# Two fused cross-attention layers on one core: four layer-1 weight transposes placed between the four chunks of a layer-0 context product

## The chip, the core and the metric

One Trainium2 chip, one of its cores. The metric is device time in microseconds (us) of one execution of the kernel; lower is better. Engines are named as the profile names them: PE (TensorE matmul), PEld (TensorE weight load), DVE (VectorE), ACT (ScalarE), POOL (GpSimd), SP (SyncE). L472 is line 472 of the kernel before.

## What is computed

Two cross-attention layers, batch 8, 256 queries of width 128, 512 context rows of width 64. All data is float32.

```python
# layer 0 (softmax over the 256 queries, axis=1), then layer norm
q = x @ Wq + bq;  k = ctx @ Wk + bk;  v = ctx @ Wv + bv
w = softmax(q @ k.T / sqrt(128), axis=queries)
x = layernorm(w @ v + x) * gamma + beta
# layer 1 (softmax over the 512 context rows), then output product and residual
Q = x @ Wq1 + bq1;  K = ctx @ Wk1 + bk1;  V = ctx @ Wv1 + bv1
a = softmax(Q @ K.T / sqrt(128), axis=context)
out = x + (a @ V) @ Wo + bo
```

## The kernel before

Everything fits on the chip, so the kernel loads all inputs once and then works through the eight batches as a software pipeline. Each engine has one hand-written instruction stream: a loop over a step number i, in which each line issues one stage for batch i minus some lag. The streams are tied together by semaphores only. Every engine executes its stream strictly in the written order, so a wait holds back all that is written after it on that engine.

The stages of one batch b that matter here, in order:

- Layer 0. `mm_s0` (L394, L395) makes the scores, DVE takes the maxima (L687), ACT the exponentials `w0` (L561, L563). POOL scales the context rows by the inverse sums (`ctxz`). `mm_rT` (L472) is the context product: four chunks c of 128 context rows, accumulated into `RT`, which lies in PSUM bank 4 (the same bank as `WT[:, 0]`). Each chunk is one float32 matmul, which the machine executes as two passes, each with its own weight load. The chunks come as two halves, `mm_rT(b, 0)` and `mm_rT(b, 1)`, each of which waits for its half of `ctxz` and `w0`.
- DVE copies `RT` to memory (`copy_rT`, L769). `mm_y` (L484) multiplies by the value weights into `Y`, which lies in PSUM bank 5 (the same bank as `WT[:, 1]`). DVE adds the residual (`add_x`, L714), which reads `Y` and raises `yx_ready`. Then follow the statistics (L702, L705), the norm (L596, L754), transposes of the normed rows (L408) and layer 1's query product (L415).
- Layer 1. `mm_s1` (L423, L424) makes the scores, two halves n of 128 queries; DVE takes the maxima (`max1`, L720), ACT the exponentials `w1` (`exp1`, L581). `mm_w1T(b, n)` (L437) transposes half n of `w1`, four transposes of 128x128 into `WT[:, n]`, one pass each. ACT writes the rounded copy (`round_w1T`, L588), DVE the remainder (`low_w1T`, L733). `mm_r1T` (L460) is the context product of layer 1, ACT copies it (L617), `mm_out` (L496) makes the output, DVE finishes it (`write_out`, L744).

`mm_w1T(b, 1)` writes the bank in which `Y` lies. So before its transposes it waits for the weights of its own batch (`w1_ready[1]`), for the earlier remainder to have left the bank (`w1T_lready[1]`), and for `add_x` of batch b+3 to have read `Y` (`yx_ready`, `min(b + 4, B)`).

In step i PE's order ends: `mm_y(i-2)`, second half of `mm_s0(i)`, `mm_g1(i-4)`, first part of `mm_r1T(i-6)`, then `mm_rT(i-1, 0)`, `mm_rT(i-1, 1)`, `mm_w1T(i-5, 1)`. So in steps 5 to 8 the context product of batches 4 to 7 is directly followed by the transposes of batches 0 to 3; in steps 9 to 12 there is no context product any more and the transposes of batches 4 to 7 stand alone.

On DVE the order around the two products is: ... `low_w1T(.., 0)`, `max0(.., 1)`, `add_x`, `invert_z0`, `low_g1`, `variance`, `repeat_g1`, `copy_rT`, `norm`, `invert_z1`, `max0(.., 0)`, `low_w1T(.., 1)`, ... Within PE's step i, the `add_x` that the transposes wait for is that of batch i-2, and the `copy_rT` that follows the product is that of batch i-1.

Of the kernel before, what the change touches and what calls it, by code (L numbers as in the profile page):

```python
# [30 lines left out]
P = 128  # L31
B, T, E = 8, 256, 128
# [3 lines left out]
NM = M // P  # L36
# [25 lines left out]
def build(nc, xT, xr, ctxT, ctx, packA, packB, wv0, rows, out):  # L62
    es = ExitStack()
    with es:
        def sb(name, shape, dt=F32):
            return es.enter_context(nc.sbuf_tensor(name, shape, dt))

        def ps(name, shape, dt=F32):
            return es.enter_context(nc.psum_tensor(name, shape, dt))

        def sem(name):
            return es.enter_context(nc.semaphore(name))
# [15 lines left out]
        ident = sb("ident", [P, P])  # L88
# [33 lines left out]
        w1 = sb("w1", [P, 2, NT, M])  # L122
# [12 lines left out]
        WT = ps("WT", [P, NT, NM, P])  # L135
# [40 lines left out]
        def two(name):  # L176
            return [sem(f"{name}_{h}") for h in range(2)]
# [6 lines left out]
        s0_mm, nmax0_ready, w0_ready = two("s0_mm"), two("nmax0_ready"), two("w0_ready")  # L184
        rz0_ready, ctxz_ready = two("rz0_ready"), two("ctxz_ready")
        rT_mm, rT_ready, y_mm = two("rT_mm"), sem("rT_ready"), sem("y_mm")
# [8 lines left out]
        w1T_mm, w1T_hready, w1T_lready = two("w1T_mm"), two("w1T_hready"), two("w1T_lready")  # L195
# [136 lines left out]
        def _(pe):  # L332
            t = nc.tensor
# [15 lines left out]
            def prepare_products():  # L349
                pe.wait_ge(pb_in, 16)  # L350
                pe.wait_ge(small_in, 32)
                pe.wait_ge(consts_ready, 2)
                pe.wait_ge(prep_act, 1)
                pe.wait_ge(prep_dve, 2)
                t.matmul(pbq1, pb[:, B_WQ1:B_WQ1 + E], pb[:, B_BETA:B_BETA + 1], start=True, stop=True)
                t.matmul(pW1, pb[:, B_WQT1:B_WQT1 + E], pb[:, B_WKT1:B_WKT1 + R], start=True, stop=True).then_inc(prep_mm, 1)
                t.matmul(pWvo, pb[:, B_WVT1:B_WVT1 + 2 * L], pb[:, B_WO1:B_WO1 + E], start=True, stop=True)
                t.matmul(pgamma, ones[0:1], rows_sb[0:1, E:2 * E], start=True, stop=True)
                t.matmul(pbias, ones[:, :], rows_sb[:, 0:E], start=True, stop=False)
                t.matmul(pbias, pb[:, B_BV1:B_BV1 + P], pb[:, B_WO1:B_WO1 + E], start=False, stop=True).then_inc(prep_mm, 1)  # L360

            def prepare_bias():
                pe.wait_ge(prep_dve, 4)
                t.matmul(pbg1, pb[:, B_WKT1:B_WKT1 + R], bq1b[:, :], start=True, stop=True).then_inc(prep_mm, 1)
# [58 lines left out]
                t.matmul(S1[:, n], g1_hh[:, b % 2, n * P:(n + 1) * P], cT_hl[:, b], start=True, stop=False)  # L423
                t.matmul(S1[:, n], g1_lq[:, b % 2, n * P:(n + 1) * P], cT_h1[:, b], start=False, stop=True).then_inc(s1_mm[n], 1)  # L424

            def mm_w1T(b, n):
                pe.wait_ge(w1_ready[n], b + 1)
                if n == 0:
                    pe.wait_ge(rT_ready, min(b + 5, B))
                if n == 0 and b >= 1:  # L430
                    pe.wait_ge(w1T_lready[0], b)
                if n == 1:
                    pe.wait_ge(yx_ready, min(b + 4, B))
                if n == 1 and b >= 1:
                    pe.wait_ge(w1T_lready[1], b)
                for c in range(NM):
                    last = t.transpose(WT[:, n, c], w1[:, b % 2, n, c * P:(c + 1) * P], ident[:, :])  # L437
                last.then_inc(w1T_mm[n], 1)

            def mm_r1T(b, part):  # L440

# [19 lines left out]
                                    start=(part == 0 and c == 0), stop=(part == 1 and c == NM - 1))  # L461
                last.then_inc(r1T_mm[part], 1)

            def mm_rT(b, h):
                if h == 0 and b >= 5:
                    pe.wait_ge(w1T_lready[0], b - 4)
                if h == 0 and b >= 1:
                    pe.wait_ge(rT_ready, b)
                pe.wait_ge(ctxz_ready[h], b + 1)
                pe.wait_ge(w0_ready[h], b + 1)  # L470
                for c in range(2 * h, 2 * h + 2):
                    last = t.matmul(RT, ctxz[:, b % 2, c], w0[:, b % 2, c], start=(c == 0), stop=(c == NM - 1))  # L472
                last.then_inc(rT_mm[h], 1)

            def mm_y(b):
                pe.wait_ge(rT_ready, b + 1)
# [22 lines left out]
            def if_batch(step, b, *half):  # L499
                if 0 <= b < B:  # L500
                    step(b, *half)
# [6 lines left out]
            for i in range(-1, B + 7):  # L508
                if_batch(mm_s0, i, 0)
                if_batch(mm_r1T, i - 7, 1)  # L510
                if_batch(mm_g0, i + 1)
                if_batch(mm_w1T, i - 6, 0)
                if_batch(mm_s1, i - 5, 1)
                if_batch(mm_ynT, i - 4)
                if_batch(mm_out, i - 7)
                if_batch(mm_s1, i - 5, 0)
                if i == 1:
                    prepare_products()
                if_batch(mm_y, i - 2)
                if_batch(mm_s0, i, 1)  # L520
                if_batch(mm_g1, i - 4)
                if_batch(mm_r1T, i - 6, 0)
                if_batch(mm_rT, i - 1, 0)
                if_batch(mm_rT, i - 1, 1)
                if_batch(mm_w1T, i - 5, 1)
                if i == 2:
                    prepare_bias()

# [326 lines left out]
```

## Time and profile before

| what | value |
|---|---|
| median of 2 runs | 91.73 us (91.39 and 92.08) |
| profiled execution, its own time | 91.23 us |
| its span, first to last instruction | 89.4 us |
| around the span | 1.83 us |
| PE busy | 73.3 us (82%) |
| DVE busy | 64.5 us (72%) |
| ACT busy | 57.9 us (65%) |
| POOL busy | 51.5 us (58%) |
| mean granted TensorE clock | 0.952 of full speed |

The profiled execution is one run of the program under the hardware profiler. Its span leaves out what lies before the first and after the last instruction. A busy share is an average over very different stages: loads and preparation up to about 22 us, a dense middle from about 37 to 62 us, and a thinning tail. Matmuls are pipelined: a row's start is when it begins, its end is modelled, and consecutive matmuls overlap in the rows. How fast they follow one another is read from their starts, or from the chain, which counts only the time that each adds.

### The profile page before, as it was taken

What the parts mean: (1) busy time and instruction counts of PE and PEld (TensorE: products, weight loads), DVE (VectorE), ACT (ScalarE), POOL (GpSimd) and SP (SyncE); (2) the same over time, 40 slices, a digit from 0 to 9 for tenths busy, and PEclk for the clock granted to TensorE, in tenths of its full rate; (3) what the DMA queues carried; (4) which work ended last, traced back from release to release, by engine and by line L of the source; (5) the groups of instructions that cost most, each with busy time, mean ns of one, the idle gap of its engine ahead of it and who ended that gap; (6) DMA issues with size and microseconds to landing.
All of it is one profiled execution on the core that took longest, in us unless ns stands there. A gap on an engine that the chain in (4) does not pass through costs nothing.

```text
span 89.4 us, 1789 instructions
## 1 busy us (share of the span) xinstructions
PE 73.3 (82%) x445; PEld 58.5 (65%) x445; DVE 64.5 (72%) x184; ACT 57.9 (65%) x167; POOL 51.5 (58%) x95
## 2 busy tenths in 40 slices
PE   5987499200999999799999999999989999968530
PEld 3746487000887777587897997877868787857420
DVE  4646526100358889989999999998799999994520
ACT  0644948200174979979999989862968898948010
POOL 6564904036166878699899897884564753632000
PEclk9999999985569999999999999999999999999996
DMA  1889999999994000000630049010010010102101
GB/s 48 272 218 248 236 319 226 163 254 265 230 271 73 7 4 4 0 4 0 75 49 0 0 37 244 12 56 14 0 59 4 0 59 0 59 1 65 59 0 59
DMA packets 8027, 8.26 MB, mean 92 GB/s; under 512 B 3599, under 2 KB 6610, under 8 KB 7826
## 3 DMA queue, kind: packets, MB, share of 16 engines
q1 hardware_dynamic: 4436, 5.63, 25.8%
q0 software_dynamic: 3424, 2.36, 16.1%
q10 hardware_dynamic: 158, 0.16, 0.6%
q8 instruction: 4, 0.07, 0.3%
q14 instruction: 5, 0.04, 0.2%
HBM read 7.10 MB, written 1.05 MB: 91 GB/s over the span
## 4 chain that ended last, share of the span: by engine, by line
PE 60%; DMA 18%; issue 6%; ACT 5%; DVE 3%; SPq 2%; POOL 2%; DVEq 1%
DMA cT_hl<-in_ctxT 13%; PE WT L472 12%; PE bank L460 9%; PE WT L437 8%; DMA ctxT_sb<-in_ctxT 5%; PE bank L496 5%; PE S L423 5%; PE S L394 4%; PE S L424 4%; PE WT L484 3%; PE S L395 3%; PE bank L415 3%; PE bank L372 2%; DVE o_sb L744 2%; PE bank L408 2%
## 5 line engine op out<-in xcount | busy, mean ns | idle before, releaser
L687 DVE TENSOR_REDUCE nmax<-S 128x2 f32<-128x512 f32 x16 | 10.9, 684 | 7.9 <-PE S L395 7.7
L394 PE MATMUL S<-g_hh,cT_hl 128*128 128x256 f32 x32 | 10.6, 351 | 6.8 <-DMA cT_hl<-in_ctxT 6.0
L472 PE MATMUL WT<-w,ctxz 128*65 128x256 f32 x64 | 15.5, 385 | 0.1
L236 POOL TENSOR_TENSOR cT_hl<-ctxT_sb,cT_h 64x512 fp32r<-64x512 f32 x8 | 10.5, 1316 | 7.4 <-DMA cT_h<-in_ctxT 4.5
L553 ACT ACTIVATE g_hh<-bank,bg_high,high_g 97x256 fp32r<-97x256 f32 x8 | 4.5, 568 | 13.4 <-PE bank L372 13.4
L581 ACT ACTIVATE w<-S,nmax 128x512 f32<-128x512 f32 x16 | 11.1, 693 | 1.8 <-DVE nmax L720 1.7
L394 PEld LDWEIGHTS S<-g_hh,cT_hl 128*128 128x128 f32 x32 | 6.6, 206 | 8.1 <-issue 6.9
L472 PEld LDWEIGHTS WT<-w,ctxz 128*65 128x65 f32 x64 | 8.8, 141 | 4.5 <-DVE w1T_l L733 0.3
L733 DVE TENSOR_TENSOR w1T_l<-WT,w1T_h 128x512 fp32r<-128x512 f32 x16 | 10.9, 680 | 1.1 <-ACT w1T_h L588 1.1
L588 ACT ACTIVATE w1T_h<-WT 128x512 fp32r<-128x512 f32 x16 | 9.6, 598 | 2.8 <-PE WT L437 2.5
L720 DVE TENSOR_REDUCE nmax<-S 128x1 f32<-128x512 f32 x16 | 10.9, 684 | 0.5 <-PE S L424 0.4
L254 POOL TENSOR_TENSOR ctxz<-ctx_sb,rz 128x130 f32<-128x130 f32 x16 | 6.5, 405 | 8.0 <-DVE rz L694 7.6
L283 POOL TENSOR_TENSOR x1b<-x1g,bias_bc 128x256 f32<-128x256 f32 x8 | 5.9, 735 | 7.6 <-DVE o_sb L744 7.3
L437 PE MATMUL WT<-ident,w 128*128 128x128 f32 x64 | 9.6, 272 | 0.5 <-issue 0.5
L395 PE MATMUL S<-g_lq,cT_h 97*128 97x256 f32 x32 | 9.0, 299 | 0.0
L561 ACT ACTIVATE w<-S,nmax 128x256 f32<-128x256 f32 x16 | 7.6, 474 | 1.5 <-DVE nmax L687 1.4
L437 PEld LDWEIGHTS WT<-ident,w 128*128 128x128 f32 x64 | 7.5, 140 | 1.4 <-issue 0.6
L423 PE MATMUL S<-cT_hl,g_hh 128*128 128x512 f32 x16 | 7.7, 481 | 0.5 <-ACT bias_bc L543 0.5
L460 PE MATMUL bank<-w1T_h,c_hl 128*128 128x256 f32 x32 | 6.1, 313 | 1.9 <-DVE o_sb L744 1.7
L563 ACT ACTIVATE w<-S,nmax 128x256 f32<-128x256 f32 x16 | 7.6, 473 | 0.0
L338 PE MATMUL S<-warm 128*128 128x256 bf16 x27 | 5.2, 354 | 2.4 <-ACT w L563 1.4
L744 DVE SCALAR_TENSOR_TENSOR o_sb<-bank,rz,x1b 128x128 f32<-128x128 f32 x16 | 4.9, 346 | 3.3 <-PE bank L496 3.1
(92 smaller groups left out, 181.1 us busy)
## 6 DMA issues: line engine op xcount, KB each, us to landing
out<-o_sb SPq DMA_DIRECT2D x8, 128.0 KB, 1.8
ctx_sb<-in_ctx SPq DMA_DIRECT2D x1, 520.0 KB, 16.2
xT_sb<-in_xT SPq DMA_DIRECT2D x1, 512.0 KB, 11.3
ctxT_sb<-in_ctxT SPq DMA_DIRECT2D x1, 512.0 KB, 13.0
x_sb<-in_xr SPq DMA_DIRECT2D x1, 512.0 KB, 19.3
cT_h<-in_ctxT POOLq DMA_DIRECT2D x1, 512.0 KB, 11.0
cT_hl<-in_ctxT POOLq DMA_DIRECT2D x1, 512.0 KB, 10.5
c_hl<-in_ctx POOLq DMA_DIRECT2D x1, 512.0 KB, 5.8
```

Of the source, the lines that this page charges most:

```text
L236: pool.tensor_tensor(cT_hl[0:L, b], ctxT_sb[0:L, b * M:(b + 1) * M], cT_h1[0:L, b].bitcast(F32), ALU.subtract).then_inc(cT_ready, 1)
L394: t.matmul(S0[:, c], cT_hl[:, b, c * P:(c + 1) * P], g0_hh[:, b % 2], start=True, stop=False)
L395: last = t.matmul(S0[:, c], cT_h1[:, b, c * P:(c + 1) * P], g0_lq[:, b % 2], start=False, stop=True)
L423: t.matmul(S1[:, n], g1_hh[:, b % 2, n * P:(n + 1) * P], cT_hl[:, b], start=True, stop=False)
L437: last = t.transpose(WT[:, n, c], w1[:, b % 2, n, c * P:(c + 1) * P], ident[:, :])
L460: last = t.matmul(R1T, c_hl[:, b, c], (w1T_h, w1T_l)[part][:, b % 2, c], start=(part == 0 and c == 0), stop=(part == 1 and c == NM - 1))
L472: last = t.matmul(RT, ctxz[:, b % 2, c], w0[:, b % 2, c], start=(c == 0), stop=(c == NM - 1))
L581: a.activation(w1[:, b % 2, n], S1[:, n], ACT.Exp, bias=nmax1[:, b % 2, n:n + 1], accum_out=z1[:, b % 2, n:n + 1]).then_inc(w1_ready[n], 1)
L588: a.activation(w1T_h[:, b % 2, :, n * P:(n + 1) * P], WT[:, n], ACT.Copy).then_inc(w1T_hready[n], 1)
L687: v.tensor_reduce(nmax0[:, b % 2, 2 * h:2 * h + 2], S0[:, 2 * h:2 * h + 2], AX.X, ALU.max, negate=True).then_inc(nmax0_ready[h], 1)
L720: v.tensor_reduce(nmax1[:, b % 2, n:n + 1], S1[:, n], AX.X, ALU.max, negate=True).then_inc(nmax1_ready[n], 1)
L733: v.tensor_tensor(w1T_l[:, b % 2, :, n * P:(n + 1) * P], WT[:, n], w1T_h[:, b % 2, :, n * P:(n + 1) * P].bitcast(F32), ALU.subtract).then_ ...
```

## The change

The context product of layer 0 no longer comes as two halves that are called one after the other. One call runs all four chunks, and after each chunk issues one of the four transposes that followed the product before. What the transposes wait for is split off into `wait_w1T`; it now stands behind the first chunk and ahead of the first transpose, so that chunks 1 to 3 are behind it too. The waits of the chunks are the same and in the same places; the signals `rT_mm` are raised by the same chunks, and `w1T_mm[1]` by the last transpose. In steps 1 to 4 there is nothing to interleave, in steps 9 to 12 the transposes run alone as before. `mm_w1T(b, 0)`, the other half, stays where it was.

```diff
-            def mm_w1T(b, n):
+            def wait_w1T(b, n):
                 pe.wait_ge(w1_ready[n], b + 1)
                 if n == 0:
                     pe.wait_ge(rT_ready, min(b + 5, B))
...
                     pe.wait_ge(yx_ready, min(b + 4, B))
                 if n == 1 and b >= 1:
                     pe.wait_ge(w1T_lready[1], b)
+
+            def transpose_w1(b, n, c):
+                last = t.transpose(WT[:, n, c], w1[:, b % 2, n, c * P:(c + 1) * P], ident[:, :])
+                if c == NM - 1:
+                    last.then_inc(w1T_mm[n], 1)
+
+            def mm_w1T(b, n):
+                wait_w1T(b, n)
                 for c in range(NM):
-                    last = t.transpose(WT[:, n, c], w1[:, b % 2, n, c * P:(c + 1) * P], ident[:, :])
-                last.then_inc(w1T_mm[n], 1)
+                    transpose_w1(b, n, c)
...
-            def mm_rT(b, h):
-                if h == 0 and b >= 5:
+            def mm_rT(b, transposed):
+
+                if b >= 5:
                     pe.wait_ge(w1T_lready[0], b - 4)
-                if h == 0 and b >= 1:
+                if b >= 1:
                     pe.wait_ge(rT_ready, b)
-                pe.wait_ge(ctxz_ready[h], b + 1)
-                pe.wait_ge(w0_ready[h], b + 1)
-                for c in range(2 * h, 2 * h + 2):
+                for c in range(NM):
+                    if c % 2 == 0:
+                        pe.wait_ge(ctxz_ready[c // 2], b + 1)
+                        pe.wait_ge(w0_ready[c // 2], b + 1)
                     last = t.matmul(RT, ctxz[:, b % 2, c], w0[:, b % 2, c], start=(c == 0), stop=(c == NM - 1))
-                last.then_inc(rT_mm[h], 1)
+                    if c % 2 == 1:
+                        last.then_inc(rT_mm[c // 2], 1)
+                    if transposed is not None:
+                        if c == 0:
+                            wait_w1T(transposed, 1)
+                        transpose_w1(transposed, 1, c)
...
-                if_batch(mm_rT, i - 1, 0)
-                if_batch(mm_rT, i - 1, 1)
-                if_batch(mm_w1T, i - 5, 1)
+                if 0 <= i - 1 < B:
+                    mm_rT(i - 1, i - 5 if i >= 5 else None)
+                else:
+                    if_batch(mm_w1T, i - 5, 1)
```

## Rows read from the trace of the kernel before

**Rows 1.** The chain that ended last, four of its pieces (start us, us, what).
```profile
40.38 1.73 PE WT L472 x8
42.11 0.44 PE WT L437 x4
...
59.51 0.69 DVE w1T_l L733
60.25 1.94 PE WT L472 x8
```

**Rows 2.** By stretch: us, busy PE, PEld, DVE, ACT, POOL, then granted clock, DMA.
```profile
39.40:56.60 17.20, 17.20 (x115) 14.36 (x114) 17.00 (x53) 16.19 (x51) 15.47 (x28) 1.00 0.44 54
62.40:67.50 5.10, 4.64 (x35) 4.01 (x33) 4.57 (x12) 4.03 (x10) 2.71 (x5) 1.00 0.09 26
```

**Rows 3.** PE's timeline, context product and transposes, steps 5 to 7 (start us, us).
```profile
40.22 1.89 PE L472 MATMUL WT<-w,ctxz 128*65 128x256 f32 x8
41.94 0.60 PE L437 MATMUL WT<-ident,w 128*128 128x128 f32 x4
46.73 1.94 PE L472 MATMUL WT<-w,ctxz 128*65 128x256 f32 x8
48.51 0.60 PE L437 MATMUL WT<-ident,w 128*128 128x128 f32 x4
53.80 1.89 PE L472 MATMUL WT<-w,ctxz 128*65 128x256 f32 x8
55.53 0.60 PE L437 MATMUL WT<-ident,w 128*128 128x128 f32 x4
```

**Rows 4.** Timeline of step 9: weight loads and passes of the transposes that stand alone.
```profile
67.09 0.14 PEld L437 LDWEIGHTS WT<-ident,w 128*128 128x128 f32 x1 [0.64 <-issue]
67.09 0.20 PEld L437 LDWEIGHTS WT<-ident,w 128*128 128x128 f32 x2 [0.64 <-issue]
67.12 0.41 PE L437 MATMUL WT<-ident,w 128*128 128x128 f32 x2 [0.46 <-issue]
```

**Rows 5.** Timeline: the first two weight loads of `mm_r1T` after a stall.
```profile
79.87 0.19 PEld L460 LDWEIGHTS bank<-w1T_h,c_hl 128*128 128x128 f32 x1 [1.09 <-issue]
79.87 0.30 PEld L460 LDWEIGHTS bank<-w1T_h,c_hl 128*128 128x128 f32 x2 [1.09 <-issue]
```

**Rows 6.** DVE's timeline: add_x of batches 3 to 7.
```profile
40.59 0.41 DVE L714 TENSOR_TENSOR y<-WT,x_sb 128x256 f32<-128x256 f32 x1
47.20 0.41 DVE L714 TENSOR_TENSOR y<-WT,x_sb 128x256 f32<-128x256 f32 x1
54.01 0.41 DVE L714 TENSOR_TENSOR y<-WT,x_sb 128x256 f32<-128x256 f32 x1
60.11 0.41 DVE L714 TENSOR_TENSOR y<-WT,x_sb 128x256 f32<-128x256 f32 x1
66.61 0.41 DVE L714 TENSOR_TENSOR y<-WT,x_sb 128x256 f32<-128x256 f32 x1
```

**Rows 7.** DVE's timeline: copy_rT of batches 4 to 7, and low_w1T in two steps.
```profile
42.48 0.42 DVE L769 COPY rT<-WT 65x256 f32<-65x256 f32 x1
49.02 0.42 DVE L769 COPY rT<-WT 65x256 f32<-65x256 f32 x1
55.84 0.42 DVE L769 COPY rT<-WT 65x256 f32<-65x256 f32 x1
56.80 0.69 DVE L733 TENSOR_TENSOR w1T_l<-WT,w1T_h 128x512 fp32r<-128x512 f32 x1 [0.21 <-ACT w1T_h L588]
62.23 0.42 DVE L769 COPY rT<-WT 65x256 f32<-65x256 f32 x1 [0.39 <-PE WT L472]
63.29 0.69 DVE L733 TENSOR_TENSOR w1T_l<-WT,w1T_h 128x512 fp32r<-128x512 f32 x1 [0.32 <-ACT w1T_h L588]
```

**Rows 8.** ACT's timeline: end of exp1 in step 5, and round_w1T in step 7.
```profile
40.34 0.22 ACT L581 ACTIVATION_READ_ACCUMULATOR w<-S,nmax 128x1 f32 x1
56.16 0.60 ACT L588 ACTIVATE w1T_h<-WT 128x512 fp32r<-128x512 f32 x1 [0.49 <-PE WT L437]
```

## The prediction

> **What bounds the kernel now.** I read the chain of waits first, to see which engine sets the end in the stretch that the diff touches. It runs through PE without a break there: eight passes of the context product add 1.73 us, or 0.216 us a pass, and the four transposes behind them 0.44 us, or 0.11 us each [rows 1]. The table by stretch then shows how little room is left around them. From 39.40 to 56.60 us PE is busy for all of the 17.20 us, and DVE for 17.00 [rows 2]. So in steps 5 to 7 two engines are full at once. Time taken out of PE alone would soon meet DVE, and a hole made in either is hardly refilled. In step 8 DVE has idle time again, and the chain passes through it (`low_w1T`, then the product at 60.25) [rows 1, 7].
>
> The timelines give the two distances that matter. One is from `add_x`, which frees the bank, to the transposes. The other is from the last pass of the product to `copy_rT`.
>
> **Part 1, the transposes as work.** Sixteen transposes in four steps move; none is added or removed. Would each become shorter with its weight load under a product pass? Rows 4 speak to that, since there the transposes start after a stall. The first load begins at 67.09, the second at 67.09 + 0.20 - 0.14 = 67.15. A transpose's load of 128 columns is thus through in 0.06 us. One pass is listed as 0.60 - 3 x 0.11 = 0.27 us long [rows 3], so the second of two begins at 67.12 + 0.41 - 0.27 = 67.26. That is 0.11 us after its load began and 0.05 us after that load was through. The load is not what spaces the transposes at 0.11 us; I take the pass itself for it. Bounds: 0.11 us each (no gain) and, if something of the load is in the spacing after all, 0.05 us each, the load's own 0.06 us taken off. The second would be worth 4 x 0.055 = 0.22 us a step. I take no gain.
>
> The Trainium skill, "TensorE: Matmul & The Clock Gate", section "LDWEIGHTS (loading the stationary operand)", puts a load at its column count over 1.2 GHz. By that rule, 128 columns would take an estimated 107 ns, the transposes would be bound by their loads, and interleaving would pay; it is the fourth rival below. The trace agrees with it for `mm_r1T`, whose second load begins 0.30 - 0.19 = 0.11 us after the first [rows 5], and not for the transposes, with 0.06 us.
>
> Switching between product and transpose seems free. Step 5 starts its product at 40.22, and 40.22 + 1.73 = 41.95 is where the first transpose starts (41.94) [rows 1, 3]. A load that nothing hides costs 1.94 - 1.89 = 0.05 us at the head of the product [rows 3]. Bounds for a new switch: 0 and 0.05 us; I take 0, which is what the row of the switch itself shows.
>
> **Part 2, the wait comes earlier.** This is where the cost is. The wait for `add_x` now stands six passes earlier, 6 x 0.216 = 1.30 us. Until now the product covered it. What happens without cover can be seen in step 9, where no product is left: `add_x` ends at 66.61 + 0.41 = 67.02 [rows 6], the load starts 0.07 us later and the first pass 0.06 us after that, in all 0.13 us. The idle time there is 0.46 us, listed as "issue" [rows 4]. Step by step:
>
> - Step 5: the first transpose would start at 41.94 - 1.30 = 40.64 [rows 3]. `add_x` ends at 41.00 [rows 6], so it starts at 41.13. PE stands still for 0.49 us.
> - Step 6: 48.51 - 1.30 = 47.21, against 47.61 + 0.13 = 47.74: 0.53 us.
> - Step 7: 55.53 - 1.30 = 54.23, against 54.42 + 0.13 = 54.55: 0.32 us.
> - Step 8: the product starts at 60.25 with an open load [rows 1], so the first chunk is through at 60.25 + 0.05 + 0.43 = 60.73. `add_x` allows 60.52 + 0.13 = 60.65. No wait.
>
> The other waits moved forward don't bind. The closest is `exp1` in step 5, whose sum is read out at 40.34 + 0.22 = 40.56 [rows 8], before `add_x`. Behind the waiting transpose stand chunks 1 to 3 of the product, then all of the next step on PE.
>
> **Part 3, the product ends later.** Its last pass now has three transposes ahead of it, 0.33 us, and the stall. `copy_rT` waits for it. In step 8 DVE already does: the product ends at 60.25 + 1.94 = 62.19 and the copy starts at 62.23, so 0.04 us after it [rows 1, 7]. In steps 5 to 7 the product ends at 42.11, 48.67 and 55.69 [rows 3], and the copy starts at 42.48, 49.02 and 55.84 [rows 7]. Less the 0.04 us, that is slack of 0.33, 0.31 and 0.11 us. All that stands behind `copy_rT` on DVE is late with it, the next `add_x` too, and that holds PE up again. So the stalls add up instead of overlapping:
>
> - Step 5: PE 0.49 us late. `copy_rT` is late by 0.49 + 0.33 - 0.33 = 0.49 us, and DVE with it.
> - Step 6: both enter 0.49 late, so the stall of 0.53 stays: PE 1.02 late. `copy_rT`: 1.02 + 0.33 - 0.31 = 1.04. DVE has 0.20 us of idle time in all these steps [rows 2]; I let it take back the 0.02.
> - Step 7: 1.02 + 0.32 = 1.34 for PE. `copy_rT`: 1.34 + 0.33 - 0.11 = 1.56, and the 0.21 us of idle time ahead of `low_w1T` [rows 7] takes that back to 1.35.
> - Step 8: everything comes 1.34 later. The copy is 0.33 us later still, and the 0.32 us of idle time before the next `low_w1T` [rows 7] covers it. ACT waits for the last transpose, as in step 7 [rows 8], and that comes no later. Nothing after step 8 is touched, so nothing is given back.
>
> **The sum.** 0 for the work, +1.34 us for the waits: 91.23 + 1.34 = 92.6 us on the profiled execution. That execution is 0.5 us below the median shown; on the median it would be 93.1. I take 92.8. The granted clock is 1.00, its upper level of 2.4 GHz, throughout the stretch [rows 2], and the 0.46 us of idle time in step 9 [rows 4], near the longest stall expected, did not lower it [rows 2]. I charge nothing for the clock.
>
> **Rivals.**
>
> 1. *DVE makes up for it.* If `copy_rT` can be late without `add_x` being late, only the longest stall counts: +0.53 us, about 92.0. For it: DVE's operations often start before the one ahead is listed as ended, so real room could hide in its rows. Against: 17.00 us busy of 17.20 [rows 2].
>
> 2. *Every switch exposes a load.* Interleaving makes six more switches a step, 24 in all. If each costs the 0.05 us of an open load, 1.2 us comes on top: +2.54, about 94.1, slower by over 2%. It decides from (1.83 - 1.34) / 24 = 0.02 us a switch, 1.83 us being 2%. For it: no row shows a product pass right behind a transpose. Against: the switch from product to transpose shows no gap [rows 1, 3], and 0.216 us a pass leaves room for a load of 0.05 us.
>
> The same page of the Trainium skill, section "Measured speedup vs the span model", says that a weight load overlaps matmuls in flight only when the row groups differ. The product's passes, all on 128 rows, follow each other at 0.216 us with 0.05 us of load hidden in each [rows 1, 3], so the trace doesn't agree here; by the rule this rival would be likelier.
>
> 3. *The waits are hidden after all.* Then nothing changes: 91.2 to 91.7. Against: step 9 shows this very wait holding PE [rows 4, 6].
>
> 4. *Shorter transposes.* At 0.055 us less each, PE gets back 0.22 us a step. The stalls stay, since they wait for DVE, and the feedback through `copy_rT` shrinks by 0.165 us a step. Worked through as above: PE is late by 0.27, then about 0.6, then 0.75 us, and step 8 returns some: about +0.6, 92.1. With no stall as well it would be -0.88, about 90.6, the only way to a real gain, and still within 2%.
>
> **How the numbers follow.** The forecast (+0.9 to +1.7 us, 92.1 to 93.4) gets 0.58, rival 1 gets 0.14, rival 2 gets 0.15, rival 3 gets 0.03, rival 4 gets 0.10, of which 0.02 without a stall. Within 2% (about what a measurement of this kernel can tell from no change) are all but rival 2 and the outer edges: slower 0.17, same 0.81, faster 0.02. The range of 91.8 to 93.8 takes in the forecast on either base, most of rivals 1 and 4, and leaves out rivals 2 and 3.
>
> **What would show it.** In the new trace: passes of transposes standing singly between pairs of product passes; idle time of PE of about 0.3 to 0.5 us ahead of the first transpose in steps 5, 6 and 7, ended by `add_x`, and none in step 8; idle time of DVE of about 0.5 us ahead of `copy_rT` in those steps; product passes 0.216 us apart except where one transpose of 0.11 us stands between them. A distance of 0.05 us there would speak for rival 4, one of 0.16 us for rival 2. The prediction is wrong if PE shows no idle time there, or if DVE waits for `copy_rT` and the span still doesn't grow.

## The result and the profile after

The changed kernel takes 93.48 us (median of 11 runs, 91.77 to 95.65), the kernel before, timed beside it, 91.78 us (10 runs, 90.55 to 92.76). The ratio is 1.0167, with a 95% interval of 1.0086 to 1.0247: slower by more than its scatter, and less than 2% in the middle. The ratio, here and below, compares only the fast executions of each kernel, those near its shortest time, so it is not the quotient of the two medians. The profiled execution has a span of 90.0 us, against 89.4 us before.

Spans can't be subtracted to find the cause, because PE's wait for the input loads ends at a different time in each execution (22.22 us before, 21.05 us in the changed kernel). So I use a stretch that starts behind that wait, and in which neither trace shows an engine waiting for a load: from DVE's first maximum of layer 1 to the start of the product in step 8. In the kernel before that is 38.37 to 60.25 us, 21.88 us long. In the changed kernel it is 37.63 to 60.86 us, 23.23 us long: **+1.35 us**. From the product of step 8 to the end of the last `write_out`, the two take 26.92 and 26.86 us. So all of the loss lies in the stretch, and the rows below place it in steps 5 to 7.

The busy times of the changed kernel for what was 39.40 to 56.60 us, with the columns of [rows 2]:

```profile
38.65:57.20 18.55, 17.75 (x114) 14.03 (x112) 16.76 (x52) 16.63 (x51) 15.73 (x28) 1.00 0.38 50
```

PE, full before, now idles 0.80 us by its listed (overlapping) matmuls, and DVE 1.79 us instead of 0.20. The granted clock is 1.00 as before.

PE's timeline of the changed kernel (start us, us), where L481 is the product and L438 the transpose. The rows answer to [rows 3]:

```profile
39.48 0.59 PE L481 MATMUL WT<-w,ctxz 128*65 128x256 f32 x2
40.41 0.30 PE L438 MATMUL WT<-ident,w 128*128 128x128 f32 x1 [0.34 <-DVE y L729]
40.55 0.59 PE L481 MATMUL WT<-w,ctxz 128*65 128x256 f32 x2
40.98 0.27 PE L438 MATMUL WT<-ident,w 128*128 128x128 f32 x1
41.09 0.59 PE L481 MATMUL WT<-w,ctxz 128*65 128x256 f32 x2
...
46.53 0.65 PE L481 MATMUL WT<-w,ctxz 128*65 128x256 f32 x2
47.50 0.30 PE L438 MATMUL WT<-ident,w 128*128 128x128 f32 x1 [0.33 <-issue]
47.64 0.59 PE L481 MATMUL WT<-w,ctxz 128*65 128x256 f32 x2
...
54.10 0.59 PE L481 MATMUL WT<-w,ctxz 128*65 128x256 f32 x2
54.82 0.30 PE L438 MATMUL WT<-ident,w 128*128 128x128 f32 x1
54.96 0.59 PE L481 MATMUL WT<-w,ctxz 128*65 128x256 f32 x2
...
60.86 0.65 PE L481 MATMUL WT<-w,ctxz 128*65 128x256 f32 x2
61.35 0.27 PE L438 MATMUL WT<-ident,w 128*128 128x128 f32 x1
61.46 0.59 PE L481 MATMUL WT<-w,ctxz 128*65 128x256 f32 x2
```

Two things are to be seen. First, a transpose that nothing holds up costs 0.11 us between product passes (40.98 to 41.09), as it did between other transposes, and two passes keep their 0.43 us (40.55 to 40.98). Interleaving changes neither. Second, the first transpose of a step waits. Its pass begins 0.11 us before the next product pass, that is at 40.44, 47.53 and 54.85. The first chunk is through 0.43 us after the product's start, plus 0.05 us in step 6, where the first load is open: 39.91, 47.01 and 54.53. PE stands still for 0.53, 0.52 and 0.32 us, and in step 8 for 0.01 us.

The weight load of a transpose that does not wait begins under the second product pass of the chunk ahead of it. For the transpose at 40.98 that pass starts at 40.55 + 0.22 = 40.77:

```profile
40.77 0.14 PEld L438 LDWEIGHTS WT<-ident,w 128*128 128x128 f32 x1
```

DVE's timeline of the changed kernel, with `add_x` (L729), `copy_rT` (L784) and the `low_w1T` of step 8 (L748). The rows answer to [rows 6, 7]:

```profile
39.85 0.41 DVE L729 TENSOR_TENSOR y<-WT,x_sb 128x256 f32<-128x256 f32 x1
42.26 0.42 DVE L784 COPY rT<-WT 65x256 f32<-65x256 f32 x1 [0.55 <-PE WT L481]
46.99 0.41 DVE L729 TENSOR_TENSOR y<-WT,x_sb 128x256 f32<-128x256 f32 x1
49.36 0.42 DVE L784 COPY rT<-WT 65x256 f32<-65x256 f32 x1 [0.58 <-PE WT L481]
54.31 0.41 DVE L729 TENSOR_TENSOR y<-WT,x_sb 128x256 f32<-128x256 f32 x1
56.67 0.42 DVE L784 COPY rT<-WT 65x256 f32<-65x256 f32 x1 [0.57 <-PE WT L481]
63.17 0.42 DVE L784 COPY rT<-WT 65x256 f32<-65x256 f32 x1 [0.71 <-PE WT L481]
63.91 0.69 DVE L748 TENSOR_TENSOR w1T_l<-WT,w1T_h 128x512 fp32r<-128x512 f32 x1
```

The waiting transposes start their pass 0.13 to 0.18 us after `add_x` ends (40.26, 47.40, 54.72). DVE in turn now waits 0.55 to 0.58 us for the product ahead of `copy_rT`. In step 8 that wait has grown from 0.39 to 0.71 us, and the `low_w1T` after it starts 3.05 us after the product, against 3.04 us before (63.29 - 60.25). The later copy is covered there.

### The profile page after: what moved, and what is told of

Its sections match the earlier page's. It is cut to its first block, busy times and chain, and to the rows that moved or that the text cites. A ratio compares the mean times of both kernels' runs of the same rounds, so it can differ in the third digit from the quotient of the medians.

```text
span 90.0 us, 1789 instructions
## 1 busy us (share of the span) xinstructions
PE 74.5 (83%) x445; PEld 58.6 (65%) x445; DVE 64.2 (71%) x184; ACT 58.6 (65%) x167; POOL 51.1 (57%) x95
## 4 chain that ended last, share of the span: by engine, by line
PE 58%; DMA 17%; issue 8%; DVE 5%; ACT 4%; SPq 2%; POOL 2%; DVEq 1%
DMA cT_hl<-in_ctxT 12%; PE WT L481 12%; PE WT L438 9%; PE bank L467 9%; PE bank L510 4%; PE S L423 4%; DMA ctxT_sb<-in_ctxT 4%; PE S L424 3%; PE S L394 3%; PE WT L498 3%; PE S L395 3%; PE bank L415 2%; PE bank L372 2%; DVE o_sb L759 2%; POOL cT_hl L236 2%
## 5 line engine op out<-in xcount | busy, mean ns | idle before, releaser
L481 PE MATMUL WT<-w,ctxz 128*65 128x256 f32 x64 | 17.6, 397 | 0.1
L438 PE MATMUL WT<-ident,w 128*128 128x128 f32 x64 | 11.7, 275 | 1.2 <-issue 0.8
L748 DVE TENSOR_TENSOR w1T_l<-WT,w1T_h 128x512 fp32r<-128x512 f32 x16 | 10.9, 679 | 0.6 <-ACT w1T_h L603 0.6
L481 PEld LDWEIGHTS WT<-w,ctxz 128*65 128x65 f32 x64 | 8.9, 147 | 3.5 <-issue 0.8
L438 PEld LDWEIGHTS WT<-ident,w 128*128 128x128 f32 x64 | 7.7, 141 | 4.2 <-issue 2.2
L423 PE MATMUL S<-cT_hl,g_hh 128*128 128x512 f32 x16 | 7.7, 483 | 0.5 <-ACT bias_bc L558 0.5
```

The lines of the kernel that those rows point to most:

```text
L748: v.tensor_tensor(w1T_l[:, b % 2, :, n * P:(n + 1) * P], WT[:, n], w1T_h[:, b % 2, :, n * P:(n + 1) * P].bitcast(F32), ALU.subtract).then_ ...
```

## The experiments

All stretches run from DVE's first maximum of layer 1 to the product of step 8, unless another is named. Not tried: taking `Y` out of the bank that the transposes write, which would take the wait away altogether. The kernel's tiles already lie in all of its eight banks, so `Y` would share another one; which wait that would bring is not shown.

**1. Only the wait moved.** The transposes go back behind the product, the wait stays behind the first chunk.

```diff
                     if transposed is not None:
                         if c == 0:
                             wait_w1T(transposed, 1)
-                        transpose_w1(transposed, 1, c)
+                if transposed is not None:
+                    for c in range(NM):
+                        transpose_w1(transposed, 1, c)
```

> The changed kernel, but with the four transposes together behind the product again; only the wait for them stays where the change put it, behind the first chunk. Measured from DVE's first maximum of layer 1 to the start of the product in step 8 (21.88 us in the kernel before, 23.23 us in the changed one, +1.35). Theory (the wait for add_x stalls PE, and the late product then makes DVE late through copy_rT): stalls of about 0.49, 0.20 and 0.01 us in steps 5, 6 and 7, since the product is not lengthened by transposes and copy_rT has 0.33, 0.31 and 0.11 us of room; +0.70 us in all. Rival 'DVE makes up for it': +0.53 us. Rival 'the interleaving itself costs' (switches, loads in the open): 0, since nothing is interleaved here.

Measured: 38.94 to 62.20 us, 23.26 us, **+1.38**; ratio 1.0221 (1.0163 to 1.0279). The wait alone costs all that the change costs, and nothing is interleaved here, so the rival on switches falls. The rival that DVE makes up for it (+0.53) falls too. But the theory's own number, +0.70, is missed. The stall of step 5 in this kernel's PE timeline:

```profile
40.80 0.59 PE L481 MATMUL WT<-w,ctxz 128*65 128x256 f32 x2
41.74 1.48 PE L481 MATMUL WT<-w,ctxz 128*65 128x256 f32 x6 [0.34 <-DVE y L731]
```

DVE's timeline behind it, with `copy_rT` (L786), the maxima of layer 0 (L704), those of layer 1 (L737) and the next `add_x` (L731):

```profile
43.26 0.42 DVE L786 COPY rT<-WT 65x256 f32<-65x256 f32 x1 [0.23 <-PE WT L481]
...
44.18 0.69 DVE L704 TENSOR_REDUCE nmax<-S 128x2 f32<-128x512 f32 x1 [0.17 <-PE S L395]
...
45.52 0.69 DVE L737 TENSOR_REDUCE nmax<-S 128x1 f32<-128x512 f32 x1
...
48.31 0.41 DVE L731 TENSOR_TENSOR y<-WT,x_sb 128x256 f32<-128x256 f32 x1
```

The same maxima in DVE's timeline of the kernel before:

```profile
43.16 0.67 DVE L687 TENSOR_REDUCE nmax<-S 128x2 f32<-128x512 f32 x1
...
44.41 0.68 DVE L720 TENSOR_REDUCE nmax<-S 128x1 f32<-128x512 f32 x1
```

and, in PE's, the scores that the second of them reads:

```profile
43.97 0.40 PE L424 MATMUL S<-cT_h,g_lq 97*128 97x512 f32 x1
```

This stretch began 0.57 us later than in the kernel before (38.94 against 38.37). Less that, `copy_rT` is late by 0.21 us, near the 0.16 that the theory gives (0.49 of stall less 0.33 of room). The next maxima are late by 0.45 us, now waiting for layer 0's scores, and the one after by 0.54 us, the whole stall. In the kernel before, that last maximum starts 0.04 us after its scores end (43.97 + 0.40 = 44.37): it has no room. So here PE hands its stall to DVE through the scores that it makes right after the product, although `copy_rT` is late by only 0.21 us, and the next `add_x` is late by as much as the maximum (48.31 - 47.20 - 0.57 = 0.54).

**2. `copy_rT` put later on DVE**, to cut the way back from the late product to DVE.

```diff
-                if_batch(copy_rT, i - 3)
+                if i < 7:
+                    if_batch(copy_rT, i - 3)
                 if_batch(norm, i - 5, 0)
...
                 if_batch(max0, i - 1, 0)
+                if i >= 7:
+                    if_batch(copy_rT, i - 3)
```

> The changed kernel, with DVE's copy_rT of batches 4 to 7 put behind the norm, the inversion and the first maxima that followed it, so that a late product no longer holds them up. The wait for add_x stays where the change put it. Theory: the first stall stays (about 0.5 us in step 5), DVE is no longer made late, so the second is about 0.05 us and the third gone: +0.5 to +0.65 us over the stretch instead of +1.35. Rival 'the feedback through copy_rT plays no part': the three stalls stay and it is +1.35 as in the changed kernel. Rival 'the interleaving itself costs': also +1.35.

Measured: 38.72 to 63.79 us, 25.07 us, **+3.19**; ratio 1.0392 (1.0317 to 1.0467). No expectation held, and the edit did not do what I meant. `copy_rT` in DVE's timeline:

```profile
44.54 0.41 DVE L784 COPY rT<-WT 65x256 f32<-65x256 f32 x1
```

and the other half's transposes of step 6 in PE's:

```profile
45.10 0.63 PE L438 MATMUL WT<-ident,w 128*128 128x128 f32 x4 [0.77 <-DVE rT L784]
```

I had overlooked a second reader. `mm_w1T(b, 0)` writes the bank of `RT` and waits for `copy_rT` (`rT_ready`), so the later copy stopped PE for 0.77 us there and 0.69 us a step later. The run says nothing on the feedback. It does show that `copy_rT` has little room on that side too: in the kernel before it ends at 42.48 + 0.42 = 42.90, 0.40 us ahead of those transposes (43.30). Here it starts 5.82 us after the first maximum (44.54 - 38.72), where it was 4.11 (42.48 - 38.37).

**3. `add_x` of batches 3 to 5 ahead of the maxima**, PE's order as changed.

```diff
+                if 6 <= i <= 8:
+                    if_batch(add_x, i - 3)
                 if_batch(max0, i - 1, 1)
                 if_early(round_cT_hl, i + 1)
-                if_batch(add_x, i - 3)
+                if not 6 <= i <= 8:
+                    if_batch(add_x, i - 3)
```

> The changed kernel, with DVE's add_x of batches 3 to 5 put ahead of the maxima that stood before it, which makes it 0.60 us earlier; PE's order is that of the changed kernel. Theory: add_x is then done at or before the first chunk's end in steps 5, 6 and 7, so there is no stall (at most 0.05 us), copy_rT is late by at most 0.1 us, and the stretch is that of the kernel before, +0.0 to +0.15 us. Rival 'the interleaving itself costs': +1.3 us stays. Rival 'shorter transposes pay once nothing waits': -0.6 to -0.9 us.

Measured: 40.76 to 62.67 us, 21.91 us, **+0.03**; ratio 1.0064 (0.9988 to 1.0141). PE's timeline in step 5:

```profile
42.61 0.59 PE L481 MATMUL WT<-w,ctxz 128*65 128x256 f32 x2
43.04 0.29 PE L438 MATMUL WT<-ident,w 128*128 128x128 f32 x1
43.17 0.59 PE L481 MATMUL WT<-w,ctxz 128*65 128x256 f32 x2
```

The transpose follows the chunk at 0.43 us; between 41.80 and 59.00 us PE is busy for all of the 17.20 us. With the wait gone, the whole loss is gone, and interleaving gains nothing either. Both rivals on the price of transposes and switches fall. The same kernel in a second job, for its time:

> The kernel with the changed PE order and add_x of batches 3 to 5 first, once more for its time. Theory: ratio 1.000 +- 0.007 and a stretch of 21.9 us, 1.3 us under the changed kernel. Rival 'part of the loss is not in the wait': a ratio of 1.01 or more.

Measured: 41.04 to 62.92 us, 21.88 us, +0.00; ratio 0.9993 (0.9937 to 1.0049).

**4. Transposes in two late pairs**, behind chunks 3 and 4.

```diff
-                        if c == 0:
+                        if c == 2:
                             wait_w1T(transposed, 1)
-                        transpose_w1(transposed, 1, c)
+                        for d in {2: (0, 1), 3: (2, 3)}.get(c, ()):
+                            transpose_w1(transposed, 1, d)
```

> The changed kernel with the transposes in two pairs: the wait and two transposes behind the third chunk, two behind the fourth. Theory: the wait stands only two passes (0.43 us) earlier than in the kernel before, inside the 0.77 to 0.98 us that add_x leaves; no stall, the product ends 0.22 us later, which copy_rT's room covers but for 0.11 us in step 7: +0.0 to +0.1 us over the stretch. Rival 'each switch costs': about a third of +1.35, that is +0.4 us. Rival 'loads hidden under product passes shorten transposes': -0.2 to -0.4 us.

Measured: 39.44 to 61.33 us, 21.89 us, **+0.01**, as the theory had it: the wait is back inside the room that `add_x` leaves. The timed ratio, 1.0097 (1.0032 to 1.0163), did not fit, so the same kernel was timed again:

> The kernel with the transposes in two late pairs once more, for its time: the stretch of its profile was that of the kernel before (21.89 against 21.88 us), while its timed ratio was 1.010 with an interval of 1.003 to 1.016. Theory (nothing is lost in the stretch, the rest is the scatter of the load stage, which ended between 37.5 and 40.9 us in the profiles so far): the ratio falls to 1.000 +- 0.007, with the stretch at 21.9 us again. Rival 'the pairs cost something outside the stretch': 1.01 again, and a profile in which the time from the product of step 8 to the last write_out is longer than the 26.92 us of the kernel before.

Measured: 38.74 to 60.63 us, 21.89 us; ratio 0.9863 (0.9767 to 0.9958). The same kernel came out 1% slower and 1.4% faster than the kernel before, each with an interval that leaves out 1; the second ratio rests on only two executions of it. The rival of this run, a cost outside the stretch, needs the time from the product of step 8 to the end of the last `write_out`. It is 27.35 us in the first profile of this kernel and 26.88 us in the second, against 26.92 before. The 0.4 us more in the first stand at its end, in the last output product (L511), which took 0.68 us in the second profile:

```profile
86.91 1.13 PE L511 MATMUL bank<-Wvo,r1T 128*128 128x128 f32 x4 [0.76 <-ACT r1T L633]
```

The clock granted there, from 86.90 to 88.10 us, is 0.53, close to its lower level of 1.2 GHz; in the second profile it is 1.00 to the end of that product. PE had stood idle for 0.76 us ahead of it in both. So the 0.4 us are the clock's, and the same pairs run without them. In the twelve profiles the first maximum of layer 1 falls anywhere from 37.48 to 41.04 us, while the stretch behind it repeats within 0.03 us for the same kernel. I take effects below 1.5% from the stretch and not from a single timed ratio.

**5 and 6. One step at a time.** The transposes are interleaved in step 5 alone, and in step 7 alone. Each kernel was executed once (92.51 and 94.05 us), so only the stretch is read.

```diff
                 if 0 <= i - 1 < B:
-                    mm_rT(i - 1, i - 5 if i >= 5 else None)
-                else:
+                    mm_rT(i - 1, i - 5 if i == 5 else None)
+                if i != 5:
                     if_batch(mm_w1T, i - 5, 1)
```

With 7 in place of 5 it is the second of the two.

> The changed kernel with the transposes interleaved in step 5 alone; in steps 6 to 8 they follow the product as in the kernel before. Same stretch (first maximum of layer 1 to the product of step 8: 21.88 us before, 23.23 changed, 23.26 with only the wait moved). Theory (each stall is a hole in PE that nothing refills, as DVE's maxima wait for scores that PE makes right after it): the one stall of about 0.53 us and no more, +0.5 us. Rival 'only the longest stall counts, the others overlap with it': then this one step would already cost nearly all that the three cost together, +1.2 us or more. Rival 'a stall is made up later': +0 to +0.2 us.

> The changed kernel with the transposes interleaved in step 7 alone. Theory: one stall of 0.32 us, +0.3 us over the same stretch; with 0.53 for step 5 and as much for step 6 the three single costs add to 1.38, against the +1.35 measured together. Rival 'a stall is made up later' (step 7 is followed by the first idle time of DVE): +0 to +0.1 us.

Measured: step 5 alone 39.16 to 61.56 us, 22.40 us, **+0.52**; step 7 alone 40.90 to 63.10 us, 22.20 us, **+0.32**. PE's products with step 5 alone interleaved:

```profile
41.01 0.59 PE L481 MATMUL WT<-w,ctxz 128*65 128x256 f32 x2
41.95 0.30 PE L438 MATMUL WT<-ident,w 128*128 128x128 f32 x1 [0.34 <-DVE y L729]
...
48.07 1.94 PE L481 MATMUL WT<-w,ctxz 128*65 128x256 f32 x8
...
55.12 1.89 PE L481 MATMUL WT<-w,ctxz 128*65 128x256 f32 x8
...
61.56 1.94 PE L481 MATMUL WT<-w,ctxz 128*65 128x256 f32 x8
```

From the first maximum, the products of steps 6, 7 and 8 start after 8.91, 15.96 and 22.40 us. In the kernel before it was 8.36, 15.43 and 21.88 us (46.73, 53.80 and 60.25 less 38.37). The 0.5 us lost in step 5 is neither made up nor enlarged for the rest of the stretch. With 0.53 us for step 6, reckoned and not run alone, the single costs add to 0.52 + 0.53 + 0.32 = 1.37 us; measured together it was 1.35.

**7 and 8. The same wait where the kernel before shows it**, in step 9 ([rows 4]). `add_x` of batch 7 goes ahead of `low_w1T`; in run 8 also `low_w1T` of batch 2, half 0, ahead of a maximum.

```diff
+                if i == 9:               # run 8 only
+                    low_w1T(2, 0)
                 if_batch(max1, i - 6, 0)
+                if i == 10:              # runs 7 and 8
+                    add_x(7)
-                if_batch(low_w1T, i - 7, 0)
+                if i != 9:               # run 8 only
+                    if_batch(low_w1T, i - 7, 0)
...
-                if_batch(add_x, i - 3)
+                if i != 10:              # runs 7 and 8
+                    if_batch(add_x, i - 3)
```

> The kernel before (nothing interleaved), with add_x of batch 7 put ahead of DVE's low_w1T in step 9, where no product covers the wait and PE stands idle 0.46 us ahead of the transposes. Theory (this wait costs what it shows whenever it is uncovered): the idle time goes, and the time from DVE's first maximum of layer 1 to its last write_out (48.80 us in the kernel before) falls by 0.3 to 0.46 us; the remainder low_w1T is 0.33 us later, just in time for the product that reads it. Rival (the tail is bound by DVE and ACT, and PE's wait is hidden): no change, within 0.1 us.

> As the last one, and also low_w1T of batch 2, half 0, put ahead of the maximum that stood before it, since the product of step 8 waits 0.29 us for it. Theory: both waits of PE go, together 0.5 to 0.75 us less than the kernel before over the same stretch of 48.80 us. Rival (the late maximum delays the exponentials of batch 3 and with them step 9): no more gain than without this edit, or less.

Measured, from DVE's first maximum of layer 1 to its last `write_out`: run 7, 37.48 to 86.15 us, 48.67 us, **-0.13**; run 8, 38.92 to 87.29 us, 48.37 us, **-0.43**. The ratios are 0.9995 (0.9893 to 1.0097) and 0.9884 (0.9573 to 1.0195): neither is shown to beat the kernel before. Run 7's transposes of step 9 in PE's timeline, the product of step 8 ahead of them:

```profile
59.36 1.94 PE L472 MATMUL WT<-w,ctxz 128*65 128x256 f32 x8
...
65.65 0.63 PE L437 MATMUL WT<-ident,w 128*128 128x128 f32 x4
```

and the busy times around them, columns as above:

```profile
64.50:71.50 7.00, 6.69 (x47) 5.53 (x46) 6.90 (x20) 5.70 (x16) 5.14 (x10) 1.00 0.13 39
```

The wait did go: the transposes start 65.65 - 59.36 = 6.29 us after the product of step 8, 0.58 us sooner than before (67.12 - 60.25 = 6.87). But DVE is busy for 6.90 of the 7.00 us around them. The next scores on PE (L423) need DVE's `repeat_g1` (L773). In run 7:

```profile
67.18 0.29 DVE L773 CAST g_hh<-g_hh 64x256 fp32r<-64x256 f32 x1
67.52 0.51 PE L423 MATMUL S<-cT_hl,g_hh 128*128 128x512 f32 x1
```

In the kernel before:

```profile
68.06 0.29 DVE L773 CAST g_hh<-g_hh 64x256 fp32r<-64x256 f32 x1
68.42 0.48 PE L423 MATMUL S<-cT_hl,g_hh 128*128 128x512 f32 x1
```

Counted from the product of step 8, `repeat_g1` starts after 7.82 us (7.81 before) and the scores after 8.16 us (8.17 before). So PE's gain is gone at these scores: DVE does the same work in another order, and PE waits for it one stage later. Where the 0.13 us at the end come from is not shown. The theory's 0.3 to 0.46 us is missed, and the rival, that DVE binds there, is nearer. In run 8 the product of step 8 starts 21.63 us after the first maximum (60.55 - 38.92), 0.25 us sooner than before. Its -0.43 is short of the 0.5 to 0.75 expected, and more than run 7's, against its rival.

## Why the prediction came out as it did

- **What bounds the kernel.** PE and DVE are both full in steps 5 to 7 [rows 2], and a hole made there is not refilled: experiment 5 shows one stall carried through undiminished.
- **Part 1, the work.** Taken at no gain. Shown: a transpose between product passes costs 0.11 us, and interleaving without the wait leaves the stretch at +0.03 and 0.00 us (experiment 3). The fourth rival falls. The load rule of the Trainium skill ("TensorE: Matmul & The Clock Gate", section "LDWEIGHTS (loading the stationary operand)"), by which it would have paid, gives an estimated 107 ns for such a load; the trace does not agree for transposes, whose next load begins after 0.06 us [rows 4].
- **Switches.** Taken at 0, and rival 2 falls: two passes after a transpose keep their 0.43 us. The same page of the Trainium skill says, in its section "The mechanism" (not in the one that the prediction names), that a weight load overlaps matmuls in flight only when the row groups differ. The trace does not agree: the transposes' loads begin under product passes on the same 128 rows (40.77) and add nothing.
- **Part 2, the stalls.** Predicted 0.49, 0.53, 0.32 and 0 us; measured 0.53, 0.52, 0.32 and 0.01. Step 5 is longer because its first pass came 0.18 us after `add_x` and not 0.13. Moving the wait alone costs as much as the whole change (experiment 1).
- **Part 3, the way the stalls add up.** The sum was right, +1.34 predicted and +1.35 measured, but one link in it was wrong or at least not needed. The prediction let DVE be late because `copy_rT` is. Experiment 1, with the product ending only by the stall later, should then have cost +0.70 us and cost +1.38. DVE is made late by the scores as well, whose readers start 0.04 us after them. In the changed kernel both routes give about the same lateness, so its trace alone could not tell them apart. Experiment 2, which was to cut the route through `copy_rT`, did not, so what that route adds by itself stays open. The waits ahead of `copy_rT`, about 0.5 us by the prediction, are there with 0.55 to 0.58 us.
- **Step 8.** No stall, and the later copy is covered, both as predicted.
- **Rival 1**, DVE makes up for it, would have been +0.53 and falls with +1.35. **Rival 3**, no change in the stretch, falls too.

The time of 93.48 us against 92.8 lies inside the range, and just above the 93.4 at which the forecast itself ended. That fit is in part luck: the changed kernel's executions ran from 91.77 to 95.65 us. The profiled one, at 91.77, is below the 92.6 that the sum gave for it, mainly because its stretch began 0.74 us earlier (37.63 against 38.37). What bears the sum out is the stretch. By the ratio the change costs 0.0167 x 91.78 = 1.5 us (0.8 to 2.3), in which the 1.34 us lies.

## What to carry to other kernels

A wait moves with the instruction that it guards: before putting work between earlier work, take the time from the end of what it waits for to its old start and compare that with how far it moves (here 0.8 to 1.0 us of room against 1.3 us). Where two engines are both full and feed each other within a few hundredths of a microsecond, as here, a hole stays until the first stage with slack, and the holes of several steps add; to see along which link, look at every consumer that starts right after its input, not only at the one whose input moved. If the order is wanted for another reason, let the guard's producer run earlier, or interleave as late as the room allows: both brought the stretch back to its old length here.

## What I had not expected of the chip

Float32 transposes of 128x128 follow one another at 0.11 us although the next weight load begins 0.06 us after the first [rows 4], while for `mm_r1T`, with the same 128 columns, the second load begins 0.11 us after the first [rows 5]. And the timed ratio of one and the same kernel moved from 1.0097 to 0.9863 between two jobs, more than either interval allows (the second rests on two executions), while its stretch read 21.89 us both times.
